# Projection of the FFN layer by one level of Strassen's algorithm

## The diff under test

One level of Strassen's algorithm (seven products of quarters in place of eight) over sample halves (0 to 15, 16 to 31) x position halves (chunks 0 to 7, 8 to 15) x output halves. The work goes in four passes of 16 turns; a turn yields one half of one sample's output columns.

- Pass 0 (samples 16 to 31, output half 0) and pass 1 (samples 0 to 15, half 1): two products per turn, each over 8 chunks. Pass 2 (samples 0 to 15, half 0): two products. Pass 3 (samples 16 to 31, half 1): one product.
- On chip are two combined quarters of the weight matrix at a time (`k1`, `k2`, with high and low parts). The first `k2` is formed during `convolve` by VectorE; the later combinations are formed by GpSimd in passes 0 and 1 (`make_pair`: two loads, one operation, one store to the scratch `kpair`, 32 times) and loaded between passes, so there are three seams between weights.
- The sample's quarters are added or subtracted by GpSimd before the split (`mix`), in place in `raw`; in pass 2 a third quarter is loaded (`other`).
- Products that a later pass needs are stored to scratch in passes 0 and 1 (`c11`, `c22`), loaded, added onto and stored again; in passes 2 and 3 GpSimd adds them onto the rows of x (`x_bias`, which was VectorE's and held only the bias before).
- The adapter has banks of its own and its sum is added on its own (`y_adapter`). The loops of the four engines are unrolled. The weights of the next stage are loaded during pass 3.

```diff
+                if n % 4 == 2:
+                    j = n // 4
+                    dve.wait_ge(k_in[1], 32 * (j + 1))
+                    dve.tensor_tensor(k2[2][:, j, :], k2[2][:, j, :], k2b[:, j, :], ALU.subtract).then_inc(k_sub, 1)
...
+    sources = ((0, 1), (1, 0), (0, 1), (0,))
...
+        def place(t):
+            q, m = divmod(t, HN)
+            return q, m, m + (HN if q in (0, 3) else 0), q % 2
+        def first_unit(t):
+            return 4 * min(t, 3 * HN) + 2 * max(t - 3 * HN, 0)
...
+            def load_c(t):
+                q, m, s, _ = place(t)
+                u = t % 2
+                if t >= 2:
+                    sp.wait_ge(c_lo, first_unit(t - 1))
+                if q < 3:
+                    sp.dma_start(raw[u][:, :], scr["ct"][s]).then_inc(c_in[u], 16)
+                else:
+                    sp.dma_start(raw[u][:, 0:HALF], scr["ct"][s][:, 0:HALF]).then_inc(c_in[u], 16)
+                    sp.dma_start(raw[u][:, HALF:L], scr["ct"][m][:, 0:HALF]).then_inc(c_in[u], 16)
+                if q == 2:
+                    if m:
+                        sp.wait_ge(mixed, mixes(t))
+                    else:
+                        sp.wait_ge(pair_ok, 4 * KH)
+                    sp.dma_start(other[:, :], scr["ct"][m + HN][:, HALF:L]).then_inc(other_in, 16)
...
+            def load_x(t):
+                q, m, s, half = place(t)
+                u = t % 2
+                if t >= 2:
+                    sp.wait_ge(yz_st[u], 16 * (t // 2))
+                sp.dma_start(yo[u][:, :], a["x"][s, :, half * HALF:(half + 1) * HALF]).then_inc(x_in[u], 16)
...
+            for t in range(STEPS_T):
+                q = t // HN
+                more = t + 1 < STEPS_T
+                if more:
+                    load_c(t + 1)
+                    load_rows(t + 1)
+                    load_mix(t + 1)
+                load_pairs(t)
+                if q == 1:
+                    load_part(t, 1)
+                if more:
+                    load_x(t + 1)
+                    nq = (t + 1) // HN
+                    if nq in (2, 3):
+                        load_part(t + 1, 1)
+                    if nq in (1, 2, 3):
+                        load_part(t + 1, 0)
+            sp.wait_ge(c_lo, first_unit(STEPS_T - 1))
+            sp.wait_ge(z_st, 16 * (2 * HN + 1))
...
+            def mix(t):
+                q, m, s, half = place(t)
+                u = t % 2
+                one, two = raw[u][:, 0:HALF], raw[u][:, HALF:L]
+                pool.wait_ge(c_in[u], 16 * raw_loads(t))
+                if q == 0:
+                    pool.tensor_tensor(one, one, two, ALU.add).then_inc(mixed, 1)
+                elif q == 1:
+                    pool.tensor_tensor(two, two, one, ALU.add).then_inc(mixed, 1)
+                elif q == 2:
+                    pool.wait_ge(other_in, 16 * (m + 1))
+                    pool.tensor_tensor(one, one, other[:, :], ALU.add).then_inc(mixed, 1)
+                    pool.tensor_tensor(two, two, other[:, :], ALU.subtract).then_inc(mixed, 1)
+                else:
+                    pool.tensor_tensor(one, one, two, ALU.subtract).then_inc(mixed, 1)
+            def x_bias(t):
+                q, m, s, half = place(t)
+                u = t % 2
+                if m == 0:
+                    pool.wait_ge(bias_in, 16 * (q + 1))
+                pool.wait_ge(x_in[u], 16 * (t // 2 + 1))
+                if q < 2:
+                    pool.tensor_tensor(yo[u][:, :], yo[u][:, :], bias[:, :], ALU.add).then_inc(biased, 1)
+                else:
+                    i = 1 if q == 2 else m % 2
+                    pool.tensor_tensor(yo[u][:, :], yo[u][:, :], bias[:, :], ALU.add).then_inc(bias_ok, 1)
+                    pool.wait_ge(bias_ok, t - 2 * HN + 1)
+                    pool.wait_ge(part_in[i], 16 * tiles_in(t, i))
+                    pool.tensor_tensor(yo[u][:, :], yo[u][:, :], part[i][:, :], ALU.add).then_inc(biased, 1)
+            def make_pair(i):
+                pool.wait_ge(pair_in, 32 * (i + 1))
+                pool.tensor_tensor(stage[:, :], stage[:, :], other[:, :],
+                                   ALU.subtract if i < KH else ALU.add).then_inc(pair_ok, 1)
+                pool.wait_ge(pair_ok, i + 1)
+                pool.dma_start(scr["kpair"][i], stage[:, :]).then_inc(pair_st, 16)
...
+            load_b(0)
+            mix(0)
+            for t in range(STEPS_T):
+                q, m, s, half = place(t)
+                x_bias(t)
+                if m == HN - 1 and q < 3:
+                    pool.wait_ge(biased, t + 1)
+                    load_bias(q + 1)
+                if t + 1 < STEPS_T:
+                    mix(t + 1)
+                for i in pairs_at.get(t, ()):
+                    make_pair(i)
+                if (t + 1) % SPB == 0 and t + 1 < STEPS_T:
+                    load_b(t + 1)
...
+            def high(k):
+                t, prod, h = unit(k)
+                q, m, s, half = place(t)
+                src = KH * sources[q][prod] + UC * h
+                slot = UC * (k % 2)
+                act.wait_ge(mixed, mixes(t) + (1 + prod if q == 2 else 1))
+                if k >= 2:
+                    act.wait_ge(c_used, k - 1)
+                act.activation(chi[:, slot:slot + UC, :], craw[t % 2][:, src:src + UC, :], ACT.Copy).then_inc(c_hi, 1)
...
+            def kernel_load(seam, i):
+                slot, part_of = divmod(i, 2)
+                rows = seam_rows[seam][slot]
+                if rows is None:
+                    return
+                last = (seam + 1) * HN - 1
+                act.wait_ge(c_used, first_unit(last) + i + 1)
+                if seam != 0 or slot:
+                    act.wait_ge(pair_st, 16 * KH * (1, 3, 4)[seam])
+                s = slice(UC * part_of, UC * (part_of + 1))
+                act.dma_start((k2raw if slot else k1raw)[:, s, :], rows[s].rearrange("k p d -> p k d")).then_inc(k_in[i], 16)
+            def kernel_high(seam, i):
+                slot, part_of = divmod(i, 2)
+                if seam_rows[seam][slot] is None:
+                    return
+                hi, lo_raw = (k2h, k2raw) if slot else (k1h, k1raw)
+                act.wait_ge(k_in[i], 16 * (seam + 1))
+                for j in range(UC * part_of, UC * (part_of + 1)):
+                    act.activation(hi[:, j, :], lo_raw[:, j, :], ACT.Copy).then_inc(k_hi[slot], 1)
...
+            high(0)
+            rows_high(0)
+            for t in range(STEPS_T):
+                q, m, s, half = place(t)
+                last_window = windows(t) - 1
+                for j in range(windows(t)):
+                    k = first_unit(t) + j
+                    if k + 1 < UNITS:
+                        high(k + 1)
+                    if m == HN - 1 and q < 3 and j:
+                        kernel_load(q, j - 1)
+                    if m == 0 and q and j == 0:
+                        kernel_load(q - 1, 3)
+                    if j == 0 and t:
+                        y_high(t - 1)
+                        if t - 1 < HN:
+                            keep(t - 1, 1)
+                    if j == 1 and t:
+                        z_copy(t - 1)
+                        if HN <= t - 1 < 2 * HN:
+                            part_store(t - 1, 1)
+                    if j == min(2, last_window):
+                        if t:
+                            yz_store(t - 1)
+                        if t + 1 < STEPS_T:
+                            rows_high(t + 1)
+                        if q == 0:
+                            keep(t, 0)
+                        elif q < 3:
+                            part_store(t, 0)
+                        for i in weights_at(t):
+                            weights_high(i)
+                    if m == HN - 1 and q < 3 and j >= 2:
+                        kernel_high(q, j - 2)
+                    if m == 0 and q and j < 2:
+                        kernel_high(q - 1, 2 + j)
...
+            def y_adapter(t):
+                dve.wait_ge(lora_mm, t + 1)
+                dve.wait_ge(biased, t + 1)
+                add_in(t, 6, ALU.add, yo[t % 2], y_lora)
...
+            for t in range(STEPS_T):
+                q, m, s, half = place(t)
+                last_window = windows(t) - 1
+                for j in range(windows(t)):
+                    k = first_unit(t) + j
+                    if j == 0 and t:
+                        y_product(t - 1, len(sources[(t - 1) // HN]) - 1)
+                    if k + 1 < UNITS:
+                        low(k + 1)
+                    if j == 0 and t:
+                        y_low(t - 1)
+                        if HN <= t - 1 < 2 * HN:
+                            part_add(t - 1, 1)
+                    if j == 1:
+                        y_adapter(t)
+                        if t:
+                            z_use(t - 1)
+                    if j == min(2, last_window):
+                        if q < 3:
+                            y_product(t, 0)
```

(212 more changed lines are left out.)

387 lines of the change are left out of this document (197 added, 190 removed).

## What the kernel has to compute

```python
# per sample: conv output c is (128, 2048), kernel is (2048, 2048), 32 samples
def _L0_ffn_ref(x, gate, kernel, bias, lora_A, lora_B, lora_A_shared, lora_B_shared):
    base_out = jnp.matmul(x, kernel) + bias
...
    return base_out + (SCALING * delta).astype(base_out.dtype)

def _L1_cond_ref(x, embedding, W0, b0, W1, b1, W2, b2, weight, bias_k):
...
    out = jnp.einsum('boi,bih->boh', agg_w, x) + agg_b[:, :, None]
    return out

    x = x + _L0_ffn_ref(_L0_cond_ref(x, ...), L0_ffn_gate, L0_ffn_kernel, L0_ffn_bias, ...)
    x = x + _L1_ffn_ref(_L1_cond_ref(x, ...), ...)
```

## Where the time went without the edit

| | us |
|---|---|
| time before, median of 3 runs | 2710.54 (2709.97 to 2712.51) |
| the profiled execution's own time | 2713.07 |
| its span | 2711.4 |
| TensorE matmul busy | 2614.3 (96%) |
| TensorE weight load busy | 2233.7 (82%) |
| VectorE busy | 1370.0 (51%) |
| ScalarE busy | 671.6 (25%) |
| GpSimd busy | 322.7 (12%) |

### One profiled run, no edit

How to read it: one execution, slowest core, us unless ns; L and a number is a source line. 1 busy time by engine, 2 the same in 40 slices (tenths; PEclk the granted TensorE clock), 3 DMA queues, 4 the chain that set the end, 5 groups by cost and what they waited for, 6 DMA issues and landing times. The chain is left out here.

```text
span 2711.4 us, 39495 instructions
## 1 busy us (share of the span) xinstructions
PE 2614.3 (96%) x14804; PEld 2233.7 (82%) x14804; DVE 1370.0 (51%) x2496; ACT 671.6 (25%) x1171; POOL 322.7 (12%) x264
## 2 busy tenths in 40 slices
PE   7599998999999999998999999999988999999998
PEld 4499997888888888887888888888878999999997
DVE  2287783343434334336334434343446766766766
ACT  0000001222212222214222222221223444444443
POOL 0288881000000000000000000000001000000000
PEclk9799999999999999999999999999998999999999
DMA  7677773333333333336333323333344444344343
GB/s 225 198 283 285 273 289 124 123 115 112 120 116 118 116 108 128 116 125 232 109 112 122 124 102 121 122 111 115 119 162 163 155 155 164 146 160 163 141 163 116
DMA packets 130906, 410.09 MB, mean 151 GB/s; under 512 B 28280, under 2 KB 51328, under 8 KB 105072
## 3 DMA queue, kind: packets, MB, share of 16 engines
q1 hardware_dynamic: 88592, 214.04, 23.5%
q10 hardware_dynamic: 30272, 137.38, 12.6%
q0 software_dynamic: 11968, 57.64, 6.3%
HBM read 264.95 MB, written 144.05 MB: 151 GB/s over the span
## 5 line engine op out<-in xcount | busy, mean ns | idle before, releaser
L984 PE MATMUL bank<-khi,proj_chi 128*128 128x512 f32 x2048 | 812.3, 397 | 13.0 <-DVE proj_clo L803 13.0
L984 PE MATMUL bank<-klo,proj_chi 128*128 128x512 f32 x2048 | 806.3, 394 | 0.0
L984 PE MATMUL bank<-khi,proj_clo 128*128 128x512 f32 x2048 | 646.9, 397 | 0.0
L803 DVE TENSOR_TENSOR proj_clo<-raw,proj_chi 128x512 fp32r<-128x512 f32 x256 | 176.3, 689 | 604.7 <-ACT proj_chi L787 603.0
L984 PEld LDWEIGHTS bank<-khi,proj_chi 128*128 128x128 f32 x2048 | 385.4, 188 | 104.5 <-issue 13.1
L984 PEld LDWEIGHTS bank<-klo,proj_chi 128*128 128x128 f32 x2048 | 385.5, 188 | 95.3
L984 PEld LDWEIGHTS bank<-khi,proj_clo 128*128 128x128 f32 x2048 | 385.3, 188 | 94.6
L787 ACT ACTIVATE proj_chi<-raw 128x512 fp32r<-128x512 f32 x256 | 161.3, 632 | 1088.7 <-PE bank L984 756.2
L448 POOL TENSOR_TENSOR conv_e<-xb 128x1024 f32<-128x1024 f32 x128 | 253.4, 2012 | 150.2 <-POOLq L85 112.2
L460 PE MATMUL bank<-taps,conv_e 128*128 128x128 f32 x2048 | 239.8, 279 | 5.9 <-POOL conv_e L448 5.9
L460 PEld LDWEIGHTS bank<-taps,conv_e 128*128 128x128 f32 x2048 | 233.9, 194 | 11.2 <-POOL conv_e L448 6.2
(11 more groups left out here) (191 smaller groups left out, 2714.0 us busy)
## 6 DMA issues: line engine op xcount, KB each, us to landing
raw<-scr_ct SPq DMA_DIRECT2D x64, 1024.0 KB, 4.9
xb<-in_xph SPq DMA_DIRECT2D x32, 1024.0 KB, 8.9
scr_ct<-conv_ct ACTq DMA_DIRECT2D x32, 1024.0 KB, 5.4
proj_yo<-in_x SPq DMA_DIRECT2D x64, 512.0 KB, 3.7
scr_z<-proj_zo ACTq DMA_DIRECT2D x64, 512.0 KB, 2.6
scr_yz<-proj_yo ACTq DMA_DIRECT2D x64, 512.0 KB, 2.7
raw<-scr_z SPq DMA_DIRECT2D x32, 1024.0 KB, 4.9
att_yz<-scr_yz POOLq DMA_DIRECT2D x32, 1024.0 KB, 5.1
```

Of the source, the lines that this page charges most:

```text
L803: dve.tensor_tensor(clo[:, s, :], craw[u % 2][:, s, :], chi[:, s, :].bitcast(F32), ALU.subtract).then_inc(c_lo, 1)
L984: mm = pe.matmul(out[h][:, :], lhs[:, kc, :], rhs[:, kc, h * BANK:(h + 1) * BANK], start=(kc == 0 and lhs is chi and rhs is khi), stop=(kc ...
```

## On the chip

The kernel now needs 0.53% more time.

The kernel with the change takes 2727.21 us (median of 5 runs, 2721.11 to 2730.4) against 2711.99 us before: ratio 1.0053, 95% interval 1.0037 to 1.0069. It is 15 us slower, where 2628 us was predicted. The profiled execution took 2722.16 us, its span is 2720.5 us.

A forecast was written before the change was run, and what follows sets the result against it. TensorE was taken to bound the changed stage: 2710 - 179 (matmuls left out) + 80 (last pass) + 20 (seams) + 10 (combined quarters) - 7 (earlier next-stage weights) = 2634 us; predicted 2628, range 2580 to 2668.

The forecast's parts named there:

- those passes should stay at TensorE's pace: First three passes: VectorE (39% busy) and DMA (0.34) have room for the added work, so turns stay 24.7 us.
- the forming of combined weights: Combined quarters formed by GpSimd in pass 0 and in the convolution: may cost 10 us.
- way to slower: GpSimd's sequential pairs and tripled transfers stretch all 48 full turns by 4 us or more, 190 us; slower 0.05.
- one chain that closes once per turn over the double-buffered rows: Last pass: mix, split, copy, statistics, store, load, GpSimd additions take about 18.5 us against 13.5; 80 us come back.
- The seams: Weight changes between passes: 16 subtractions and 8 MB at each of two, 10 to 15 us each, about 20 us net.

The follow-up runs named there:

- both reorderings: Against the changed kernel: GpSimd loads adapter weights before forming quarters; in the last pass copy-out, store and statistics precede the next sample's split; 2636.8 us, ratio 0.9724.

## Review

### Why the prediction was wrong

- **The gain was right.** Leaving out one product of eight was to save 768 matmuls x 0.233 = 179 us. The matmuls went, and undisturbed turns kept their 24.7 us (13.5 in the last pass).
- **The main cause of the outcome: all of it was given back as stalls of TensorE**, 83 us in the last pass, 64 us in five turns of the first two passes, 32 us more than before at the seams, where one pass's weights give way to the next's (178 us together). So the kernel took 2727.2 us against 2712.0 before. Half of the loss, 90 us, came not from the added work but from where waits stand in the engines' fixed orders: two reorderings of the same instructions bring the kernel from 2727.2 to 2636.8 us, 2.8% below before.
- **The step that failed: "those passes should stay at TensorE's pace".** The prediction took the first three passes, with 48 full turns, to run unhindered beside the added work. It was concluded from the idle shares of VectorE and DMA, and only 10 us were set down for the forming of combined weights. What GpSimd's order makes others wait for was left out. The loads of the next group's adapter weights, 4 transfers of 128 KB, stood behind two of these formings on GpSimd. ScalarE stood 20.8 us in its order for them in one turn, and the turns before a new group took 32 to 44 us instead of 24.7. With these loads issued first the turns took 24.7 to 24.9 us and the kernel 2672.7 us. That term was missing: 54.5 us in the median, 61.5 in the spans of the profiled executions. The forming itself was not dearer than the 10 us set down for it: with the loads still behind but nothing formed the kernel took 2664.9 us, 8 us below the one with the loads first and everything formed, and the runs of the two overlap. The prediction's way to slower had named the right place, GpSimd's load, operation and store in sequence, but as a stretch of every full turn, 190 us with the traffic. Of the 48 only the five before a new group and the five at the seams were more than 1 us too long, and the DMA share was higher (0.77 for 0.64) in the faster kernel.
- **The last pass was right in size, 80 us forecast and 83 measured, but in part by luck.** The prediction put all of it down to one chain that closes once per turn over the double-buffered rows. The forecast period was 18.5 us, measured 19.0 on average; its links are all in the trace, GpSimd's additions at 2.4 us where 2.0 was taken from the stage before. But opening that chain by letting the copy out and the store go ahead of the next split saved 35 us (28 of them in the turns of the last pass), a third to two fifths of the loss: turns went to 17.2 us. Behind it stood the adapter weights again: without new ones in this pass, 19 us less. Then 31 us were left that no run removed. In that kernel's trace a longer chain, from one mix (GpSimd's addition of a sample's quarters) through sums, store, load and additions to the next mix but one, takes 32.2 us over two turns of 16.1 us. GpSimd's operations in it take up to 3.4 us beside VectorE, and VectorE also splits the moved weights of the next stage there (1.36 us a turn). What each is worth was not tested.
- **The seams were undersized:** 20 us net forecast, 41.4 - 9.6 = 32 measured. With no weights loaded or split there, the kernel with both reorderings fell by 34.8 us, to 2602.0. The term was priced as 16 splits of 1.2 us on VectorE, hidden in part by the turn. At the worst seam four of them took 11.05 us instead of 4.63, beside GpSimd's additions, and VectorE first waited 8.0 us for a stored product that came late, which the sum did not have: with the weights left out that turn was still 6.5 us too long.
- **Not priced: the clock.** The pauses went with stretches at the lower granted clock, half of full speed. In the stage 221 matmuls started in such stretches, 0.43 us apart instead of 0.233, and took 94.6 us where 51.5 would do: 43 us, and before 5 us (24 matmuls). So some 38 of the 178 us are this. The last pass ran at a mean granted clock of 0.90, and at 0.98 with most pauses gone.
- **Loading the weights of the next stage earlier gave nothing that can be seen,** where 7 us were forecast: from the start of the last matmul of `project` to the end it took 681.5 us, 679.6 before.

### What to carry to other kernels

When work is moved to an idle engine, its busy share says little. Look through that engine's order for small things that others wait for (here 4 small loads for a group of four turns) and put them ahead of long sequences of load, operation and store. Where a pass gets shorter, recompute every chain that closes once per turn against the new length, and look for the second chain behind the first: each one opened here gave less than its own excess. Pauses of TensorE were paid twice here: 38 us of the loss were matmuls at the lower granted clock around them.

### What the hardware showed that was not expected

VectorE and GpSimd get in each other's way, and only in some operations. In the change's `project` stage (lines view by shape: busy, mean ns | idle before; then the view of one tile: min/median/max ns):

```profile
L1090 DVE TENSOR_TENSOR proj_part<-proj_part,bank 128x512 f32<-128x512 f32 x96 | 61.3, 679 | 0.0
L1136 DVE TENSOR_TENSOR k2l<-k2raw,k2h 128x1024 fp32r<-128x1024 f32 x16 | 28.1, 1816 | 0.0
```

```profile
L1074 DVE TENSOR_TENSOR proj_clo<-raw,proj_chi x224: 677/693/2944, 431.8 to 2015.3; 128x512 fp32r<-128x512 f32 x112
```

The split of the sample (two inputs in SBUF) has a median of 693 ns but a longest of 2944 ns and a mean of 900, where before it was never over 695. The addition with one input from a bank of PSUM took 679 ns on average, as before (686). The Trainium skill, "SBUF — State Buffer", section "SBUF: two separate sides", says that VectorE operations with two SBUF inputs and GpSimd operations take a shared port pair as an exclusive lock for a whole instruction, and the other blocks. The trace agrees: in the kernel with both reorderings a subtraction of 128 x 128 took 2.42 us (0.29 on average in the kernel before), ending as GpSimd's addition ended, and the next one took 3.36 instead of 1.22, with GpSimd's next addition beside it:

```profile
1821.79 2.42 DVE L1120 TENSOR_TENSOR proj_agl<-proj_ag,proj_agh 128x128 fp32r<-128x128 f32 x1
1824.13 3.36 DVE L1121 TENSOR_TENSOR proj_yl<-proj_yo,proj_yh 128x1024 fp32r<-128x1024 f32 x1
...
1821.40 2.67 POOL L877 TENSOR_TENSOR proj_yo<-proj_yo,proj_part 128x1024 f32<-128x1024 f32 x1
1824.03 2.39 POOL L861 TENSOR_TENSOR raw<-raw 128x1024 f32<-128x1024 f32 x1
```
